# Ternary weights by a rounding add on GpSimd, fp32 transposes and a sign at the PSUM eviction, with the softmax of half 1 ahead of the second layer norm of half 0

### What is the reference?

```python
scale = clip(mean(abs(w), axis=1), 1e-5)          # one per output row
tern  = clip(round(w / scale), -1, 1)
bitlinear(x, w) = x @ (tern * scale).T

h = patches @ W.T + b + pos_emb
h = h + attention(layernorm(h))                   # 16 heads, alibi bias
z = layernorm(h)
r = relu(bitlinear(z, w_fc) + gate * (z @ v.T @ fast_b.T @ u.T))   # w_fc 1024 x 256
out = h + bitlinear(r * r, w_proj)                                 # w_proj 256 x 1024
```

### Which lines change?

The weights are rounded in one instruction a tile: GpSimd computes w * (1/scale) + 1.5 * 2^23 in fp32, which leaves the rounded value in the lowest bits. TensorE turns these fp32 values against the fp32 identity, into two PSUM banks for each half of a matrix, and ScalarE takes Sign(x - 1.5 * 2^23) at the eviction, which also clips to -1, 0, 1. The comparisons, the subtractions and VectorE's copy of half of the second matrix go. VectorE takes all absolute sums of the first matrix. `fast_b` is folded into v instead of u. The lists of all engines are put in a new order: the softmax of half 1 stands ahead of the second layer norm of half 0, products with the high part go ahead of those with the low part, and the squares are dealt out anew (VectorE 0, 4 to 7; GpSimd 1 to 3).

```diff
-        fct_ps = [bank[i][:, :].bitcast(BF16) for i in (6, 3)]
-        ut_ps = [bank[4], bank[5]]
-        mlpt_ps = [bank[i][:, :].bitcast(BF16) for i in (6, 7)]
+        fct_ps = [psum[:, i:i + 2, :] for i in (6, 4)]
+        ut_ps = [bank[0], bank[1]]
+        mlpt_ps = [psum[:, i:i + 2, :] for i in (2, 6)]
...
             def turn_fc(i):
-                pe.wait_ge(identbf_done, 1)
-                pe.wait_ge(fc_ternary, (FC_DVE, FC_POOL)[i])
-                if i == 1:
-                    pe.wait_ge(fc_ternary_pool, KH - FC_POOL)
+                pe.wait_ge(fc_rounded, KH // 2 * (i + 1))
                 for k in range(KE):
                     for m in range(4):
-                        c = (k * 4 + m) * P
-                        mm = pe.transpose(fct_ps[i][:, c:c + P], fc_tern[:, 4 * i + m, k * P:(k + 1) * P],
-                                          ident_bf[:, :])
+                        mm = pe.transpose(fct_ps[i][:, k, m * P:(m + 1) * P], fc_whole[:, 4 * i + m, k * P:(k + 1) * P],
+                                          ident)
                 mm.then_inc(fct_turned, 1)
 
-            def turn_mlp():
-                pe.wait_ge(mlp_ternary, KE)
-                for i in range(2):
-                    for m in range(4):
-                        for o in range(KE):
-                            c = (m * KE + o) * P
-                            mm = pe.transpose(mlpt_ps[i][:, c:c + P],
-                                              mlp_tern[:, o, (4 * i + m) * P:(4 * i + m + 1) * P], ident_bf[:, :])
-                    mm.then_inc(mlpt_turned, 1)
+            def turn_mlp(i):
+                pe.wait_ge(mlp_rounded, KE)
+                for m in range(4):
+                    h = slice((4 * i + m) * P, (4 * i + m + 1) * P)
+                    for o in range(KE):
+                        c = (m % 2 * KE + o) * P
+                        mm = pe.transpose(mlpt_ps[i][:, m // 2, c:c + P], mlp_whole[:, o, h], ident)
+                mm.then_inc(mlpt_turned, 1)
...
-            pe.wait_ge(tail_in[1], 16)
-            for k in range(1):
-                embed(k, 3)
             pe.wait_ge(const_in, 16)
             turn(0, z, zt_ps[0], z1_ready, zt_turned)
-            for k in range(1, 3):
-                embed(k, 3)
-            fold_u()
+            pe.wait_ge(tail_in[1], 16)
+            for k in range(KF):
+                mm = embed(k, 3)
+            mm.then_inc(tok_done, 1)
             key(0)
             query(0)
-            for k in range(3, KF):
-                mm = embed(k, 3)
-            mm.then_inc(tok_done, 1)
+            turn(1, z, zt_ps[1], z1_ready, zt_turned)
+            value(0)
+            fold_v()
             score_bias(0)
             scores(0)
-            pe.wait_ge(uf_copied, 1)
-            turn(1, z, zt_ps[1], z1_ready, zt_turned)
-            value(0)
             pe.wait_ge(k_copied, 1)
             key(1)
+            pe.wait_ge(vf_copied, 1)
             query(1)
             pe.wait_ge(q_copied, 1)
             value(1)
+            pe.wait_ge(shift_ready, 1)
+            pe.wait_ge(v_copied, 1)
+            turn_u()
             score_bias(1)
             scores(1)
-            pe.wait_ge(shift_ready, 1)
+            pe.wait_ge(ut_ready, 2)
             pe.wait_ge(q_copied, 2)
-            pe.wait_ge(v_copied, 1)
             values(0)
             pe.wait_ge(v_copied, 2)
+            pe.wait_ge(k_copied, 2)
             turn_fc(0)
             pe.wait_ge(shift_ready, 2)
-            turn_u()
+            turn_fc(1)
             pe.wait_ge(duo_ready, 3)
-            turn_fc(1)
             project(0)
-            pe.wait_ge(fct_ready, 1)
-            pe.wait_ge(ut_ready, 2)
-            pe.wait_ge(k_copied, 2)
+            turn_mlp(0)
+            pe.wait_ge(fct_ready, 2)
             values(1)
+            pe.wait_ge(mlpt_ready, 1)
             turn(0, z, z2t_ps[0], z2_ready, z2t_turned)
-            pe.wait_ge(fct_ready, 2)
             turn(0, h2, h2t_ps[0], h2_ready, h2t_turned)
+            pe.wait_ge(duo_ready, 6)
+            turn_mlp(1)
+            hidden_main(0, 0, (z2t_hi,))
+            hidden_main(0, 1, (z2t_hi,))
             low_rank(0)
-            hidden_main(0, 0)
-            hidden_main(0, 1)
+            hidden_main(0, 0, (z2t_lo,))
+            hidden_main(0, 1, (z2t_lo,))
             hidden_low(0, 0)
             project(1)
             hidden_low(0, 1)
-            turn_mlp()
             hidden(0, 2)
+            pe.wait_ge(relu_ready, 2)
+            hidden(0, 3)
+            pe.wait_ge(mlpt_ready, 2)
+            mlp_out(0, 0)
+            mlp_out(0, 1)
             pe.wait_ge(h2t_ready, 1)
             turn(1, z, z2t_ps[1], z2_ready, z2t_turned)
-            pe.wait_ge(relu_ready, 2)
-            hidden(0, 3)
-            pe.wait_ge(mlpt_ready, 1)
             turn(1, h2, h2t_ps[1], h2_ready, h2t_turned)
-            pe.wait_ge(mlpt_ready_dve, 1)
-            mlp_out(0, 0)
+            hidden_main(1, 0, (z2t_hi,))
             low_rank(1)
-            hidden(1, 0)
-            mlp_out(0, 1)
+            hidden_main(1, 0, (z2t_lo,))
             pe.wait_ge(relu_ready, 6)
-            hidden(1, 1)
+            hidden_main(1, 1)
+            hidden_low(1, 0)
+            hidden_low(1, 1)
             mlp_out(0, 2)
             hidden(1, 2)
...
+            def fc_signs(i):
+                act.wait_ge(round_set, 1)
+                act.wait_ge(fct_turned, i + 1)
+                nc.scalar.activation(fc_t[:, :, i * 512:(i + 1) * 512], fct_ps[i], ACT.Sign,
+                                     bias=minus_round[:, 0:1]).then_inc(fct_ready, 1)
+
+            def mlp_signs(i):
+                act.wait_ge(mlpt_turned, i + 1)
+                nc.scalar.activation(mlp_t[:, 4 * i:4 * i + 4, :].rearrange("p (a b) e -> p a (b e)", a=2), mlpt_ps[i],
+                                     ACT.Sign, bias=minus_round[:, 0:1]).then_inc(mlpt_ready, 1)
...
-            copy_out(uf_sb[:, :, :], uf_ps.rearrange("p (m r) -> p m r", r=RANK), uf_done, 1, uf_copied)
-            fc_sums(range(0, FC_ACT))
+            norm_std(3, 0, var1, std1)
             key_spread(0, (0,))
             query_copy(0)
+            copy_out(zt_hi[1][:, :, :], zt_ps[1][:, :], zt_turned, 2, zt_hi_ready)
+            value_copy(0)
+            copy_out(vf_sb[:, :, :], vf_ps.rearrange("p (k r) -> p k r", r=RANK), vf_done, 1, vf_copied)
+            nc.scalar.activation(table_junk[:, :], eps_sb[:, :], ACT.Exp)
             mlp_sums(0)
-            norm_std(3, 0, var1, std1)
-            nc.scalar.activation(table_junk[:, :], eps_sb[:, :], ACT.Exp)
-            copy_out(zt_hi[1][:, :, :], zt_ps[1][:, :], zt_turned, 2, zt_hi_ready)
+            key_copy(1)
             exponentials(0)
-            value_copy(0)
+            key_spread(1, (0,))
+            query_copy(1)
+            for i in range(2):
+                copy_out(u_t[:, i * 512:(i + 1) * 512], ut_ps[i], ut_turned, i + 1, ut_ready)
+            value_copy(1)
             mlp_sums(1)
-            key_copy(1)
-            key_spread(1, (0, 1))
-            query_copy(1)
-            value_copy(1)
             exponentials(1)
             duo_rows(0)
-            fct = [fct_ps[i].rearrange("p (k c) -> p k c", k=KE) for i in range(2)]
-            copy_out(fc_t[:, :, 0:512], fct[0], fct_turned, 1, fct_ready)
-            for i in range(2):
-                copy_out(u_t[:, i * 512:(i + 1) * 512], ut_ps[i], ut_turned, i + 1, ut_ready)
-            copy_out(fc_t[:, :, 512:1024], fct[1], fct_turned, 2, fct_ready)
+            fc_signs(0)
+            fc_signs(1)
             nc.scalar.activation(table_junk[:, :], eps_sb[:, :], ACT.Sqrt)
+            mlp_signs(0)
             norm_std(0, 1, var2, std2)
             norm_std(1, 1, var2, std2)
+            duo_rows(1)
             copy_out(z2t_hi[0][:, :, :], z2t_ps[0][:, :], z2t_turned, 1, z2t_hi_ready)
-            duo_rows(1)
+            mlp_signs(1)
...
             low_high(0)
+            relus(0)
             squares(0)
             norm_std(2, 1, var2, std2)
             norm_std(3, 1, var2, std2)
-            copy_out(mlp_t[:, 0:4, :], mlpt_ps[0], mlpt_turned, 1, mlpt_ready)
+            relus(1)
+            relus(2)
             squares(1)
             copy_out(z2t_hi[1][:, :, :], z2t_ps[1][:, :], z2t_turned, 2, z2t_hi_ready)
             squares(2)
+            relus(3)
+            squares(3)
             low_high(1)
-            for n in range(3, HALVES * STEPS):
+            relus(STEPS)
+            for n in range(STEPS, HALVES * STEPS):
+                if n + 1 < HALVES * STEPS:
+                    relus(n + 1)
                 squares(n)
...
-                dve.wait_ge(fc_in[1], 16)
+            dve.memset(minus_round[:, :], -ROUND).then_inc(round_set, 1)
+
+            def fc_sums(i):
+                tiles = slice(i * KH // 2, (i + 1) * KH // 2)
+                dve.wait_ge(fc_in[i], 16)
```

(176 more changed lines are left out.)

82 lines of the change are left out of this document (26 added, 56 removed).

### What does the profiler show before the change?

How to read it: one execution, slowest core, us unless ns; L and a number is a source line. 1 busy time by engine, 2 the same in 40 slices (tenths; PEclk the granted TensorE clock), 3 DMA queues, 4 the chain that set the end, 5 groups by cost and what they waited for, 6 DMA issues and landing times.

```text
span 74.2 us, 2187 instructions
## 1 busy us (share of the span) xinstructions
PE 65.0 (88%) x902; PEld 57.6 (78%) x902; DVE 52.1 (70%) x106; ACT 39.7 (54%) x82; POOL 40.2 (54%) x46
## 2 busy tenths in 40 slices
PE   4999999999999869986678799749999999999950
PEld 3787888889987859974566577449899989999940
DVE  0000049760899999999999999999598344999850
ACT  6100005646794788920059991391739989769000
POOL 7300327891482999999999990000381999800000
PEclk9999999999999999999965559999999999999999
DMA  0999999999300000000000000000000000000044
GB/s 10 297 247 325 372 399 343 390 395 390 117 0 9 0 0 0 4 0 9 9 0 0 0 0 9 0 4 0 9 0 0 0 0 0 9 0 0 0 141 141
DMA packets 3497, 6.74 MB, mean 91 GB/s; under 512 B 528, under 2 KB 1296, under 8 KB 3488
## 3 DMA queue, kind: packets, MB, share of 16 engines
q1 hardware_dynamic: 3488, 6.60, 25.4%
HBM read 6.08 MB, written 0.52 MB: 89 GB/s over the span
## 4 chain that ended last, share of the span: by engine, by line
PE 54%; DVE 39%; issue 3%; ACT 1%
PE psum L312 14%; PE psum L465 10%; PE psum L496 10%; DVE fc_tern L770 7%; PE psum L505 4%; DVE prob_n L856 4%; DVE prob_t L861 3%; PE psum L475 3%; PE psum L414 3%; DVE fc_tern L765 2%; PE psum L407 2%; PE psum L332 2%; DVE k_spread L830 2%; DVE shifted L842 2%; DVE fc_sum L751 2%
## 5 line engine op out<-in xcount | busy, mean ns | idle before, releaser
L602 ACT ACTIVATE std<-mv,eps_sb 128x1 f32<-128x1 f32 x8 | 2.3, 293 | 13.8 <-DVE mv L786 13.8
L1023 POOL TENSOR_TENSOR kqv_sb<-head_sb 128x512 f32<-128x512 f32 x4 | 4.2, 1039 | 10.2 <-ACT head_sb L725 10.2
L782 DVE TENSOR_TENSOR h<-psum,pos_sb 128x256 f32<-128x256 f32 x4 | 1.6, 412 | 9.5 <-PE psum L312 9.5
L725 ACT ACTIVATE head_sb<-psum,fc_scale 128x256 f32<-128x256 f32 x16 | 6.7, 468 | 2.7 <-PE psum L475 2.7
L465 PE MATMUL psum<-zt_hi,fc_t 128*128 128x256 f32 x32 | 8.0, 284 | 0.0
L465 PE MATMUL psum<-zt_lo,fc_t 128*128 128x256 f32 x32 | 7.8, 279 | 0.0
L496 PE MATMUL psum<-sq_hi,mlp_t 128*128 128x256 f32 x32 | 7.8, 282 | 0.0
L496 PE MATMUL psum<-sq_lo,mlp_t 128*128 128x256 f32 x32 | 7.7, 279 | 0.0
L312 PE MATMUL psum<-head_sb 128*128 128x256 f32 x24 | 6.9, 456 | 0.0
L312 PEld LDWEIGHTS psum<-head_sb 128*128 128x128 f32 x24 | 5.5, 239 | 1.3 <-DMA head_sb<-head 0.3
L465 PEld LDWEIGHTS psum<-zt_lo,fc_t 128*128 128x128 f32 x32 | 6.0, 188 | 0.0
(11 more groups left out here) (123 smaller groups left out, 186.5 us busy)
## 6 DMA issues: line engine op xcount, KB each, us to landing
head_sb<-head SPq DMA_DIRECT2D x6, 256.0 KB, 4.9
fc_sb<-w_fc SPq DMA_DIRECT2D x2, 512.0 KB, 7.7
mlp_sb<-w_mlp SPq DMA_DIRECT2D x2, 512.0 KB, 9.1
tail_sb<-tail SPq DMA_DIRECT2D x2, 384.0 KB, 6.4
out_t<-tail_sb SPq DMA_DIRECT2D x4, 128.0 KB, 1.8
pos_sb<-pos SPq DMA_DIRECT2D x1, 256.0 KB, 5.4
kqv_sb<-w_k SPq DMA_DIRECT2D x1, 256.0 KB, 6.5
kqv_sb<-w_q SPq DMA_DIRECT2D x1, 256.0 KB, 6.6
```

The lines of the kernel that those rows point to most:

```text
L725: nc.scalar.activation(part[:, a, :], FCB[n][:, a * HT:(a + 1) * HT], ACT.Relu, scale=fc_scale[:, 0, m:m + 1]).then_inc(relu_ready, 1)
L1023: pool.tensor_tensor(sq[:, r, :, :], relu[:, r, :, :], relu[:, r, :, :], ALU.mult).then_inc(sq_pool, 1)
```

### What were the times without the change?

| | before |
|---|---|
| time, median of 3 runs (range) | 76.23 us (76.12 to 77.74) |
| the profiled execution: own time, span in the profile | 76.25 us, 74.2 us |
| TensorE busy | 65.0 us (88%) |
| VectorE busy | 52.1 us (70%) |
| ScalarE busy | 39.7 us (54%) |
| GpSimd busy | 40.2 us (54%) |
| chain of waits by engine | TensorE 54%, VectorE 39% |
| chain, VectorE's stretch | 18.79 to 49.17 us |
| chain, TensorE's last stretch | 49.31 to 71.55 us |
| chain, four fp32 transposes of z (line 318, at 13.96 us) | 0.44 us |
| chain, sixteen bf16 transposes of the second matrix (line 444, at 54.10 us) | 0.91 us |

### What happened to the run time?

Faster: a run takes 3.2% less time than it did.

The change took 73.66 us (median of 4 runs, 73.37 to 74.43). The kernel before took 76.98 us beside it (median of 4, 76.12 to 78.26). The ratio of the two is 0.968, with a 95% interval of 0.960 to 0.975: faster by 3.2%. Two executions of the kernel before, of 77.74 and 78.26 us, are in its median but not in the ratio, since they ran disturbed.

What follows compares the result with a forecast made beforehand. VectorE was taken to set the pace from 18.8 to 49.2 us, then TensorE to 71.6 us. Sum: 76.2 - 3.8 + 1.0 = 73.4 us, range 71.2 to 76.4.

Steps and rivals of the forecast that it cites:

- first term: Ahead of the feed-forward part: second norm of half 0 finishes near 43.5 us instead of 47.3 us, 3.8 us gained.
- the 8.03 us: VectorE's comparing and subtracting for ternary weights, 6.83 us on the first matrix, 1.20 us on the second, all on the chain.
- TensorE's clock: Each turn of eight fp32 transposes, about 0.9 us, costs twice that where the granted clock is 0.50.
- GpSimd's price: Rounding on GpSimd: about 0.4 us a tile, 1.4 us for half the second matrix, 6 us in all.
- strongest way to slower: GpSimd rounds at its comparisons' price, 13.2 us; signs delay standard deviations; end at 77.8 us; slower overall had chance 0.20.
- The turns: TensorE's four turns of 8 fp32 transposes: about 0.9 us each; its tail swaps one of 0.91 us for 0.9 us.
- second term: TensorE's feed-forward tail stands still about 1 us behind the earlier turn of half 1, where little else is queued.

Runs made afterwards that it cites:

- the relief alone: Kernel before without VectorE's part in the ternary weights, GpSimd making one comparison for each of the eight tiles: 74.12, 75.38, 76.54 and 76.76 us.

### Why was the prediction right, and what it missed?

The prediction was 73.4 us, by 3.8 us gained ahead of the feed-forward part and 1.0 us lost in it. Measured were 73.66 us. It had the place and the direction of both terms right. Both were too small, by 1.2 us each, and that these errors cancelled is luck.

**The main cause.** VectorE is relieved of the ternary weights, and its list lets it use the freed time. It starts the softmax of the second half (half 1) at 31.74 us instead of 36.56 us, and runs from there to the second norm of the first half (half 0) with waits of 1.0 us in all. That norm ends at 42.72 us instead of 47.31 us, and TensorE's feed-forward part starts at 44.28 us instead of 49.31 us. The changed kernel needs both. With instructions of the old forms put back into its new list, it took 79.25 us, 1.046 of before (of the 6.1 us by which that norm came later, 2.3 us were added waits for TensorE and ScalarE). With the work left off, but the key spread of half 1 put back behind the first softmax and the row sum of half 0 ahead of both divisions of half 1, it took 76.66 us, 1.004 of before (0.998 to 1.009). Those two places are what is new in VectorE's list there. That the softmax of half 1 stands ahead of the second norm of half 0 is not: it stood so in the old list too.

**The step that was missing.** The prediction put the whole first term down to the 8.03 us that leave VectorE, less what does not reach the end. It gave the order of VectorE's list no term. In the old order the same relief shortens the stretch from the first softmax to the norm by 1.4 us, where the change shortens it by 5.0 us: VectorE then waits elsewhere, 2.08 us for scores that wait for its own late key spread and 1.61 us for the attention rows. That a busy engine shows no waits does not mean that its work is all that holds it: the waits lay hidden under the 6.83 us of work on the first matrix. In time the relief alone is worth more than that share. The kernel before without VectorE's ternary work, and with filler products in TensorE's waits, took 74.73 us, 0.983 of before (0.974 to 0.992), about half of the change's gain; allowing for the 0.5 us that the fillers cost, it would be up to three quarters, an estimate. The old feed-forward part keeps what it is given: from the norm's end to the end of the span it is 26.9 us before, 27.4 us with the relief and the fillers, and 28.7 us in the change.

**The first term, 3.8 us.** It measured 4.6 us (47.31 - 42.72), and 0.4 us more came behind it, since the products with the high part no longer wait for the low part (2.00 us from the norm to the first product before, 1.56 us after). Of the 8.03 us, the 1.20 us on the second matrix stood behind the norm and bought nothing: VectorE now waits 1.16 us there for ScalarE's high part, and the low part is done 1.85 us behind the norm before and after. TensorE's clock, which the prediction allowed for at 0.50, stayed at 1.00 from 40 to 44 us.

**GpSimd's price.** The prediction expected 0.4 us for a tile of 256 columns, 1.4 us for 1024, and 6 us in all, done near 36 us. It measured 0.58 us (4.61 / 8), 1.11 us, 6.83 us, and done at 35.74 us. The gain hung on this step: with the old comparison in place of the rounding GpSimd took 14.20 us, the standard deviations stood behind ScalarE's signs as foreseen, and the kernel took 77.70 us. The prediction had said 77.8 us, as its strongest way to slower.

**The turns.** The prediction had 0.9 us for eight fp32 transposes; the sixteen of the first matrix took 1.97 us, a tenth more. It kept one such turn in the tail, in place of the old one of 0.91 us. In the run it lies ahead of the first product.

**The second term, 1.0 us lost.** It measured 2.2 us: TensorE was busy for 22.31 us of its last stretch (22.14 us before), but idled 2.09 us in it instead of 0.10 us. And the 0.91 us of old turns had left the stretch, so for the same work the loss is nearer 3 us. The prediction placed the loss behind the turn of half 1, where only 0.34 us lay. The largest wait, 1.23 us, was for the low part of step 1's square on GpSimd. Moving that square to VectorE left 0.97 us of it and a ratio of 0.968, as in the change. ScalarE takes the relus of steps 1 and 2 ahead of step 1's square; that this sets the wait is read from the traces and was not tried.

**Is it the clock?** Executions of the kernel before at a mean clock of 1.00 took 75.58, 75.90, 76.08 and 76.55 us on two chips. The change took 73.37 to 74.43 us at 0.996 or more. The means of these, 76.03 and 73.78 us, are 3.0% apart, so at most a small part of the 3.2% is the clock's. What stays open is how the order's share divides between the earlier key spread and the split division, which were not tried apart, and what the new lists of the other engines add.

### What carries over to other kernels?

When an engine is busy without a gap and a change takes work off it, ask what each remaining instruction would wait for at its new, earlier time, and move up whatever those waits hang on: here a 0.5 us key spread held the scores of the second half. Then price the stage that starts earlier, for it may have lived on slack that is now gone: of 5.0 us gained ahead of it, the feed-forward part gave 2.2 us back. Before work moves to a slower engine, time the very form of instruction that it will run there.

### What did the runs show of the hardware?

GpSimd's price depends on the operation as well as on the size. In these runs a comparison from fp32 to bf16 took 1.01 us for 256 columns and 3.06 us for 1024; a multiply and add from fp32 to fp32 took 0.58 and 1.11 us. Between the two sizes that is 2.7 ns a column against 0.7 ns. Whether the operation or the output type makes the difference was not tried apart. The Trainium skill, "GPSIMD Engine Reference", section "Performance pitfalls for Q7 kernels", states that a body that compares and selects costs 2.03 cycles an element unless it is unrolled by two, then 1.03. No run here shows whether that is what this comparison meets; the factor measured, 2.7 to 0.7 ns, is larger.

VectorE's normalising of half 1 took 0.94 and 1.40 us beside GpSimd's squares, where each instruction took 0.41 us in the kernel before. VectorE's timeline in the run after:

```profile
51.93 0.94 DVE L780 TENSOR_SCALAR z<-h,mv,rstd 128x256 f32<-128x256 f32 x1
...
52.98 1.40 DVE L780 TENSOR_SCALAR z<-h,mv,rstd 128x256 f32<-128x256 f32 x1
```

GpSimd's in the same run:

```profile
51.66 1.06 POOL L1009 TENSOR_TENSOR kqv_sb<-head_sb 128x512 f32<-128x512 f32 x1 [13.46 <-ACT head_sb L720]
52.97 1.26 POOL L1015 TENSOR_TENSOR sq_lo<-kqv_sb,sq_hi 128x512 fp32r<-128x512 f32 x1 [0.25 <-ACT sq_hi L727]
```

With step 1's square moved to VectorE, GpSimd was idle when the normalising ran, and each took 0.41 us. The Trainium skill, "GPSIMD Engine Reference", section "Key points", states that GpSimd shares its SBUF interfaces with VectorE, with contention for VectorE instructions in a 2-port mode or with two SBUF inputs. The rows show the slowing; whether the normalising runs in such a mode, no run here shows.

TensorE's granted clock fell to between 0.50 and 0.61, as the mean of a 4 us slice, in the profiled run of every kernel here except the change and the one with step 1's square on VectorE. Where it fell differed. In the kernel before it was 0.50 from 40 to 44 us, off the critical work: from the start of the softmax's last transposes to the first row of the norm VectorE took 1.23 us before (44.19 - 42.96) and after (39.17 - 37.94). In the profiled run of the relief alone it was 0.57 from 48 to 52 us, and the first sixteen products with the first matrix took 3.10 us instead of 1.89 us. Each fall came at or behind a stretch in which TensorE waited, but waits alone did not bring it: from 32 to 36 us TensorE was busy for 2.47 us before and 2.57 us after, and only before did the clock then fall.
